# ScalarE, not TensorE, writes the window mask into the score banks; the first tile's exponential and the output projection change places in the instruction order

## The edit

In every unit but the first tile of unit 0, the two mask matmuls of a tile are replaced by two ScalarE copies from the mask in SBUF (bf16, broadcast over the 8 heads of a bank) to the bank (128x512, f32). They wait until VectorE has read the bank's previous scores (`shifted`), and TensorE waits for them (`mask_set`) before its first score matmul. ScalarE does the masks of the second tile behind the square of projection 7, and those of the first tile of unit i behind the copy of v of projection 10. The exponential of the first tile moves on ScalarE from before the square of projection 7 to behind that of projection 8. On TensorE the output projection moves ahead of the transposes of the first tile's exponentials, and on VectorE the first tile's row sum moves behind the rotation of projection 9.

```diff
--- before.py
+++ after.py
@@ -180,6 +180,7 @@
     v_spread = [cnt("v_spread_tile0", 16 * 16), cnt("v_spread_tile1", 16 * 14)]
     c1 = Chain(sem("chain_norms"), 2 * POOL_NEWTON_OPS, passed)
     scored = cnt("scores_done", 4)
+    mask_set = cnt("mask_in_bank", 4)
     maxed = cnt("max_done", 4)
     shifted = cnt("max_taken_off", 4)
     exped = cnt("exp_done", 2)
@@ -476,6 +477,12 @@
                     dst = kT[p][:, g:g + 4, W + t * P:W + (t + 1) * P]
                 nc.scalar.activation(dst, src, ACT.Copy).then_inc(kept.sem, 1)
 
+            def set_mask(u, t):
+                for a in range(2):
+                    act.wait_ge(shifted.sem, shifted.at(u, 2 * t - 1 + a))
+                    nc.scalar.activation(A[a][:, :].rearrange("p (g d) -> p g d", d=DH),
+                                         maskb[:, t, :].unsqueeze(1).broadcast_to([P, G, DH]), ACT.Copy).then_inc(mask_set.sem, 1)
+
             def exp(u, t):
                 act.wait_ge(shifted.sem, shifted.at(u, 2 * t + 2))
                 nc.scalar.activation(prob[t][:, :, :, :], prob[t][:, :, :, :], ACT.Exp, scale=QK_SCALE).then_inc(exped.sem, 1)
@@ -546,21 +553,24 @@
                     square(i, 6)
                 if s2:
                     keep_qk(a, q, 6)
-                    exp(a, 0)
                 if s1:
                     square(i, 7)
-                    if turn is not None:
-                        split_chunk(turn, 0)
-                if s2:
+                if s2:
+                    set_mask(a, 1)
                     keep_qk(a, q, 7)
+                if s1 and turn is not None:
+                    split_chunk(turn, 0)
                 if s3:
                     keep_oT(b, p, 1, 0)
                     keep_oT(b, p, 1, 1)
                 if s1:
                     square(i, 8)
+                if s2:
+                    exp(a, 0)
+                if s1:
+                    square(i, 9)
                     if turn is not None:
                         split_chunk(turn, 1)
-                    square(i, 9)
                 if s2:
                     keep_pT(a, 0, 0)
                     keep_pT(a, 0, 1)
@@ -572,6 +582,8 @@
                     if i + 1 < L * B:
                         x_hi(i + 1)
                     keep_v(i, 10)
+                    if i:
+                        set_mask(i, 0)
                     keep_qk(i, p, 1)
                     keep_v(i, 11)
                     keep_qk(i, p, 2)
@@ -617,10 +629,12 @@
             def scores(u, p, t, half):
                 if half == 0:
                     pe.wait_ge(kept.sem, kept.at(u, 4 * (t + 1)))
-                    pe.wait_ge(shifted.sem, shifted.at(u, 2 * t))
-                    for a in range(2):
-                        nc.tensor.matmul(A[a][:, :], identb[:, :], maskb[:, t, :].unsqueeze(1).broadcast_to([P, G, DH]),
-                                         start=True, stop=False, skip_group_check=True)
+                    if u == 0 and t == 0:
+                        for a in range(2):
+                            nc.tensor.matmul(A[a][:, :], identb[:, :], maskb[:, t, :].unsqueeze(1).broadcast_to([P, G, DH]),
+                                             start=True, stop=False, skip_group_check=True)
+                    else:
+                        pe.wait_ge(mask_set.sem, mask_set.at(u, 2 * t))
                 for g in range(4 * half, 4 * half + 4):
                     for w in range(QW):
                         for a in range(2):
@@ -768,11 +782,11 @@
                     scores(a, q, 1, 0)
                 if s1:
                     project(i, 9, new)
+                if s3:
+                    out_proj(b, p, ffn)
                 if s2:
                     turn_p(a, 0, 0)
                     turn_p(a, 0, 1)
-                if s3:
-                    out_proj(b, p, ffn)
                 if s2:
                     scores(a, q, 1, 1)
                 if s1:
@@ -942,8 +956,6 @@
                     layer_out(c, c % B)
                 if s1:
                     rotate(i, 7)
-                if s2:
-                    row_sum(a, 0)
                 if s1:
                     rotate(i, 8)
                     if turn is not None:
@@ -951,6 +963,8 @@
                     rotate(i, 9)
                     if turn is not None:
                         split_chunk(turn, 1)
+                if s2:
+                    row_sum(a, 0)
                 if s3:
                     add_attention(b, b % B)
                 if s2:
```

## The computation

```python
q, k, v = split(shift_tokens(x) @ Wqkv)            # 16 heads of 64
q = rotary(l2norm(q) * q_scale); k = rotary(l2norm(k) * k_scale)
# each window of 32 queries looks at its own and the previous window's keys
mask = (it < jb) | (it > jb + w) | (jb == -1)
sim = jnp.einsum('bhwie,bhwje->bhwij', bq, bk2) * QK_SCALE
sim = jnp.where(mask, -jnp.finfo(sim.dtype).max, sim)
attn = jax.nn.softmax(sim, -1)
out = jnp.einsum('bhwij,bhwje->bhwie', attn, bv2)
x = out @ Wo + x
x = ffn_layer(shift_tokens(x)) + x                  # layer norm, W1, gelu gate, W2
```

## Baseline

| | before |
|---|---|
| median of 3 runs | 2037.47 us (2032.98 to 2042.03) |
| the profiled execution's own time | 2037.56 us |
| its span | 2035.8 us |
| granted TensorE clock, mean | 0.952 |
| TensorE matmul busy, span | 1791.7 us (88%) |
| VectorE busy, span | 1632.6 us (80%) |
| GpSimd busy, span | 1326.3 us (65%) |
| ScalarE busy, span | 1141.5 us (56%) |
| 900 to 1300 us: TensorE, VectorE, GpSimd, ScalarE busy | 391.36, 356.33, 322.36, 261.65 us of 400 |
| 900 to 1300 us: granted TensorE clock | 1.00 |

### Profiler output for the unedited kernel

One profiled execution on the slowest core, in us unless ns is written; L12 is line 12 of the kernel. 1 busy time (PEld: TensorE's weight loads), 2 busy tenths in 40 slices (PEclk: granted clock), 3 DMA queues, 4 the chain that ended last, 5 costly groups with the idle time before them and its releaser, 6 DMA issues. The chain is left out here.

```text
span 2035.8 us, 80053 instructions
## 1 busy us (share of the span) xinstructions
PE 1791.7 (88%) x32939; PEld 1336.4 (66%) x32939; DVE 1632.6 (80%) x3093; ACT 1141.5 (56%) x1991; POOL 1326.3 (65%) x2376
## 2 busy tenths in 40 slices
PE   1418894689999999989999999999999999999995
PEld 0204663467777777767777677777777776777773
DVE  4273655688898889898888988889888989888863
ACT  0401333456666666666666666666666675666652
POOL 0110001788877877878787878787878787878750
PEclk9755998799999999999999999999999999999997
DMA  3000001232222332222322224222232222322210
GB/s 93 11 0 0 1 1 31 62 102 70 60 67 63 84 83 62 64 68 70 96 64 62 66 62 110 62 67 66 60 98 73 62 67 58 76 69 67 62 46 21
DMA packets 117748, 122.73 MB, mean 60 GB/s; under 512 B 51880, under 2 KB 67336, under 8 KB 117256
## 3 DMA queue, kind: packets, MB, share of 16 engines
q1 hardware_dynamic: 117384, 117.60, 23.1%
HBM read 22.07 MB, written 1.05 MB: 11 GB/s over the span
## 5 line engine op out<-in xcount | busy, mean ns | idle before, releaser
L378 POOL TENSOR_TENSOR rotated<-times_cos,times_sin 128x512 f32<-128x512 f32 x384 | 489.4, 1280 | 53.8 <-DVE times_sin L828 53.4
L386 POOL TENSOR_TENSOR rotated<-rotated,inv_norm 128x512 f32<-128x512 f32 x384 | 395.1, 1045 | 7.5
L825 DVE TENSOR_TENSOR times_cos<-bank,rotary_tables 128x512 f32<-128x512 f32 x384 | 261.3, 680 | 135.6 <-ACT squares L459 88.6
L605 PE MATMUL bank<-w_hi,xs_hi 128*128 128x512 f32 x576 | 286.5, 497 | 41.6 <-DVE xs_lo L814 20.0
L459 ACT ACTIVATE squares<-bank 128x512 f32<-128x512 f32 x384 | 229.3, 597 | 147.9 <-PE bank L607 142.9
L828 DVE TENSOR_TENSOR times_sin<-bank,rotary_tables 128x512 f32<-128x512 f32 x384 | 261.1, 680 | 0.0
L830 DVE TENSOR_REDUCE sum_squares<-squares 128x8 f32<-128x512 f32 x384 | 259.4, 675 | 0.0
L614 PE MATMUL bank<-ident,rotated 128*128 128x128 f32 x1536 | 242.5, 281 | 6.0 <-ACT qT L477 0.8
L477 ACT ACTIVATE qT<-bank 128x512 f32<-128x512 f32 x192 | 114.8, 598 | 225.9 <-PE bank L614 225.9
L606 PE MATMUL bank<-w_lo,xs_hi 128*128 128x512 f32 x576 | 230.1, 399 | 0.0
L607 PE MATMUL bank<-w_hi,xs_lo 128*128 128x512 f32 x576 | 229.7, 399 | 0.0
(11 more groups left out here) (259 smaller groups left out, 3566.0 us busy)
## 6 DMA issues: line engine op xcount, KB each, us to landing
v_windows<-v_tokens SPq DMA_DIRECT2D x1440, 64.0 KB
w_stage<-in_Wqkv_dram SPq DMA_DIRECT2D x36, 256.0 KB, 3.5
w_o<-in_Wo_dram SPq DMA_DIRECT2D x6, 512.0 KB, 4.3
ctx_tok<-in_ctx_dram SPq DMA_DIRECT2D x8, 256.0 KB, 7.2
w<-in_W_dram SPq DMA_DIRECT2D x6, 341.0 KB
x_tok<-in_x_dram SPq DMA_DIRECT2D x8, 128.0 KB, 2.5
mrow<-in_mask_dram SPq DMA_DIRECT2D x1, 1024.0 KB, 6.5
out_dram<-y_tok SPq DMA_DIRECT2D x8, 128.0 KB, 1.8
```

The source lines that it names most:

```text
L378: nc.gpsimd.tensor_tensor(U[:, f // 4, f % 4, :], tc[:, f % 2, :], ts[:, f % 2, :], ALU.add).then_inc(added.sem, 1)
L386: nc.gpsimd.tensor_tensor(v, v, r, ALU.mult).then_inc(scaled.sem, 1)
L605: nc.tensor.matmul(out, xh[u % 2][:, tok], wh[:, c, :], start=True, stop=False)
L825: nc.vector.tensor_tensor(tc[:, f % 2, :].rearrange("p (h d) -> p h d", d=DH), Dk[k % 2][:, :].rearrange("p (h d) -> p h d", d=DH), cos, A ...
```

## Timing with the edit

The kernel now needs 4.8% more time.

The changed kernel takes 2134.04 us (median of 4 runs, 2129.68 to 2142.55) against 2037.18 us before: ratio 1.0477, 95% interval 1.045 to 1.0505. It is 97 us slower, 2 us in each of the 48 units.

A forecast was written before the change was run, and what follows sets the result against it. TensorE was taken to bound the kernel. Per unit, 1.4 us gained (mask matmuls 1.2, k copy wait 0.2) less 0.9 given back leaves 0.5; times 48 is 24 us, so 2037.5 us becomes likeliest 2014 us, range 1978 to 2040.

The forecast's parts named there:

- TensorE sets the pace: In the layer loop TensorE was taken as the pacing engine, busy for 391 of 400 us, about 33.5 us a unit.
- the whole gain: On TensorE, removing the mask matmuls was to save 1.2 us a unit, at 0.60 us a pair.
- the row sum's new place: On VectorE, row_sum between the rotations and add_attention was to give back perhaps 0.3 us a unit.
- the first tile's masks on ScalarE: On ScalarE, standing ahead of the qT copy, they were to delay TensorE's transposes and give back 0.6 us a unit.
- The wait for the last kT copy: On TensorE, part of this wait was to go as the exponential moved from ahead of the copy: some 0.2 us a unit.
- The way to a slower kernel that was named: ScalarE's q, v, k copies slip 1.4 us, TensorE loses 1.6 us a unit: 2047 us; chance of slower by over 0.5% 0.17.

## Review

### Why the prediction was wrong

It said 2014 us, faster; the change made the kernel slower, 2134 us against 2037.

**The step that failed first: "TensorE sets the pace."** It was read from TensorE's busy time, 391 of 400 us in the middle of the layer loop, and the whole gain (1.2 us a unit for the mask matmuls) hung on it. With the mask matmuls simply left out and nothing put in their place, the kernel before takes as long as with them (ratio 0.9999, interval 0.9985 to 1.0014). TensorE was just in time for what the others gave it. Its busy time fell from 391.36 to 382.71 of 400 us with no change of the kernel's time. The Trainium skill, "Perfetto Trace Analysis", section "Identifying the Most-Contended Engine", says that matmul busy share is "not a good measure of how close you are to roofline". Here a share of 98% (391.36 of 400 us) was no sign that TensorE set the pace either.

**What did set the pace could be read before.** GpSimd was idle just once in a unit for long, 2.36 us until VectorE's layer norm statistics came, and from there to the next time it had only gaps of about half a microsecond and less. In most units that wait recurs at the same length, 32.79 us apart. So the period was set by a ring: GpSimd's inverse norms and adds, VectorE's last two rotations behind these adds, its add_attention, row maxima and layer norm statistics, and GpSimd again. That GpSimd's work is in it was shown by shortening it: with one Newton step less of the inverse norms the changed kernel took 2059.3 us instead of 2134, and GpSimd's wait stayed at 3.72 us. TensorE's transposes of the layer norm end while VectorE takes the row maxima and hold up nothing.

**The main cause: the row sum's new place, priced at "perhaps 0.3 us".** The first tile's row sum and reciprocal (1.21 + 0.25 us) had stood where VectorE waited for GpSimd's add in any case. Behind rotation 9 they delay VectorE's add_attention, row maxima and statistics, and with these GpSimd. With the order changes alone (exponential, output projection, row sum) and all masks on TensorE the kernel took 2104.37 us, a unit 34.18 us instead of 32.79: 1.39 us, 63 us in 45 units (the last two of the 47 intervals between layer norm instructions carry none of it); measured were 62. With the row sum alone moved on to the end of VectorE's turn the changed kernel took 2063.66 us instead of 2134, 70 us for one pair of instructions: 1.33 us a unit make 60 of them, and the stretches at half clock (below) fit the rest.

**The second cause: the first tile's masks on ScalarE, priced at 0.6 us a unit.** The size came near and the start of the path was seen. They wait for VectorE's subtraction of the maximum and hold up the qT copy (its transposes wait 0.54 us). But the loss ends in GpSimd and not in TensorE: its adds wait 0.21 and 0.28 us for rotations 2 and 3, for which it hadn't waited before. With these masks back on TensorE these waits are gone, the kernel took 2113.1 us, and a unit is 0.5 us shorter. The links in between, the next unit's squares and rotations, are read from the timeline and weren't tested one by one. And the 0.6 us was to be set off against a gain that didn't exist, so it was a plain loss.

**The wait for the last kT copy, priced at 0.2 us gained.** It went away as forecast and brought nothing. With the exponential and row sum put back in the changed kernel, TensorE waited 1.1 us a unit for that copy, and the kernel took 2061.04 us, 73 less than the changed one.

**The way to a slower kernel that was named was too mild and had another mechanism.** It gave 2047 us, by copies on ScalarE slipping. The order of VectorE's instructions wasn't priced as a risk there at all.

Sum by the periods: 1.4 us for the row sum and 0.5 us for the first tile's masks are 1.9 us a unit, 86 us in 45 units. The rest, 11 of the 97 us, is about what the stretches at half clock (below) come to, and wasn't separated by a run. Whether the row sum in its old place with the late exponential would lose less wasn't tried, and the output projection's move wasn't run alone; it stayed moved in the kernels that came back to within 1.1% of before, where the 20 to 22 us that are left are no more than the first tile's masks account for.

### What to carry to other kernels

A high busy share shows that an engine works, not that it sets the pace: before pricing work taken off it, find the wait that recurs once in each period at the same length, and follow from its releaser around to itself, at each step by what ended last. An instruction that fills an unavoidable wait is free, and the same instruction behind that wait costs nearly its whole length (here 1.39 us of 1.46) if something in the ring comes next; so when code is moved on an engine in strict order, price both places. A cheap test of a presumed bottleneck is to leave its disputed work out of the kernel before.

### What the runs showed of the hardware

In the changed kernel TensorE's clock falls in some units. In 13 units of the profiled run, turns of a layer left out, the period is about 35.4 us instead of 34.7. Over the 5 us behind TensorE's wait for add_attention that stands just ahead of such a unit, the mean granted clock is 0.66 to 0.68; ahead of the undisturbed ones it is 1.00. The timeline around one such wait, and the granted clock in three stretches (the last but two column):

```profile
1085.00 0.44 PE L699 MATMUL bank<-ident,x_shifted 128*128 128x128 f32 x2 [1.81 <-DVE x_shifted L880]
1085.20 0.47 PE L617 MATMUL bank<-w_hi,xs_hi 128*128 128x512 f32 x1
...
1087.83 0.78 PE L617 MATMUL bank<-w_hi,xs_hi 128*128 128x512 f32 x1
...
1091.00 0.48 PE L617 MATMUL bank<-w_hi,xs_hi 128*128 128x512 f32 x1
```

```profile
1083.00:1086.00 3.00, 1.19 (x7) 0.66 (x5) 2.90 (x6) 0.90 (x2) 0.56 (x1) 1.00 0.00 0
1086.50:1087.50 1.00, 1.00 (x37) 0.83 (x32) 0.83 (x4) 0.27 (x1) 0.21 (x1) 0.50 0.06 16
...
1090.00:1092.00 2.00, 2.00 (x51) 1.60 (x36) 1.29 (x2) 1.03 (x3) 1.53 (x7) 1.00 0.17 43
```

After 1.81 us of idleness TensorE ran on at full clock (2.4 GHz) for over a microsecond, then at half (0.50, 1.2 GHz), where the same 128x512 matmul took 0.78 us instead of 0.47, and was back at 1.00 from 1090 us on. The period that begins at the next layer norm instruction (1087.29 us) is 35.51 us. One unit earlier, the wait of 1.80 us that ends at 1050.31 us is followed by no drop, and the period is 34.69 us. So a wait of this length comes before a drop in some units and not in others, and no run shows what decides it. The Trainium skill, "TensorE: Matmul & The Clock Gate", section "What's actually happening", says that the clock has these two levels and that they are set by how busy the engine has been recently. The rows show the two levels, and a drop behind an idle wait fits it. An estimate from these periods, 0.75 us in each of 13 units, is about 10 us of the loss. It goes by the trace alone: no run isolated it.
